# Turning the coming input one tile per slot in a state-space stage, with its projected blocks regrouped

**Trace summary.** One profiled execution on the slowest core, in us unless ns is written; L12 is line 12 of the kernel. 1 busy time (PEld: TensorE's weight loads), 2 busy tenths in 40 slices (PEclk: granted clock), 3 DMA queues, 4 the chain that ended last, 5 costly groups with the idle time before them and its releaser, 6 DMA issues. The chain is left out here.

```text
span 5072.9 us, 53422 instructions
## 1 busy us (share of the span) xinstructions
PE 4069.3 (80%) x16373; PEld 2520.9 (50%) x16373; DVE 3060.6 (60%) x4585; ACT 1340.8 (26%) x2497; POOL 1928.0 (38%) x1382
## 2 busy tenths in 40 slices
PE   6999999999999998899978322204888759999999
PEld 3555555555555554466655222102444436666666
DVE  5667676767676767444545799996777722222122
ACT  3444444444444443222222000000000012222222
POOL 3555455545555554000000398825787500000000
PEclk9999999999999999999967655556998879999999
DMA  3000000000000000111100100010001110000000
GB/s 100 5 5 5 5 5 5 7 5 5 5 5 5 5 5 5 40 46 37 29 7 0 66 17 0 0 8 6 7 7 7 5 34 13 8 8 8 8 8 12
DMA packets 91647, 71.14 MB, mean 14 GB/s; under 512 B 34326, under 2 KB 85338, under 8 KB 90970
## 3 DMA queue, kind: packets, MB, share of 16 engines
q1 hardware_dynamic: 80090, 65.10, 4.5%
q0 software_dynamic: 11264, 2.91, 0.9%
HBM read 49.88 MB, written 9.44 MB: 12 GB/s over the span
## 5 line engine op out<-in xcount | busy, mean ns | idle before, releaser
L1933 PE MATMUL se_b<-se_spread,se_is_lane 128*128 128x512 f32 (+1 forms) x1056 | 466.3, 582 | 112.6 <-DVE se_spread L1856 112.6
L2221 DVE SCALAR_TENSOR_TENSOR m_z<-m_by,m_gate_in,m_z 128x256 f32<-128x256 f32 x256 | 123.9, 484 | 672.9 <-PE m_by L2133 672.9
L624 POOL TENSOR_TENSOR x_skip<-x_tok,d_half 128x512 f32<-128x512 f32 x129 | 164.1, 1272 | 781.5 <-ACT x_tok L518 781.5
L2124 PE MATMUL m_bh<-m_tokT,gs_w 128*128 128x512 f32 x1024 | 453.5, 596 | 0.0
L2133 PE MATMUL m_by<-gs_w,m_hid 128*128 128x256 f32 x2048 | 452.5, 379 | 0.0
L2133 PEld LDWEIGHTS m_by<-gs_w,m_hid 128*128 128x128 f32 x2048 | 386.6, 190 | 65.3 <-issue 15.3
L745 DVE SCALAR_TENSOR_TENSOR x_act<-raw,cw,x_act 128x512 f32<-128x512 f32 x396 | 368.8, 932 | 44.4 <-ACT x_act L473 35.0
L1933 PEld LDWEIGHTS se_b<-se_spread,se_is_lane 128*128 128x128 f32 x1056 | 204.0, 208 | 306.7 <-issue 306.7
L269 PE MATMUL bank<-hT,w_in 128*128 128x512 f32 x660 | 309.9, 609 | 26.4 <-DVE z_gate L760 26.4
L2189 ACT ACTIVATE m_hid<-m_bh,gs_b 128x512 f32<-128x512 f32 x256 | 175.9, 687 | 509.2 <-PE m_bh L2124 509.2
L2124 PEld LDWEIGHTS m_bh<-m_tokT,gs_w 128*128 128x128 f32 x1024 | 194.0, 191 | 223.4 <-issue 220.8
(11 more groups left out here) (335 smaller groups left out, 7754.8 us busy)
## 6 DMA issues: line engine op xcount, KB each, us to landing
m_w<-in_W SPq DMA_DIRECT2D x32, 512.0 KB, 4.2
bc_act<-bc SPq DMA_DIRECT2D x132, 64.0 KB, 2.1
X<-in_x SPq DMA_DIRECT2D x8, 1024.0 KB, 11.0
out<-X SPq DMA_DIRECT2D x16, 512.0 KB
gs_edge<-in_edges SPq DMA_DIRECT2D x1, 4096.0 KB
te_b_word<-in_edges SPq DMA_DIRECT2D x1, 4096.0 KB, 22.3
gs_w<-in_W SPq DMA_DIRECT2D x8, 512.0 KB
se_src_row<-gs_src_rows,se_src_at POOLq DMA_INDIRECT x176
```

Source lines behind the costliest of these rows:

```text
L1933: mm = nc.tensor.matmul(bank[i][:, 0:w], is_lane[u][:, c, :], row[:, o:o + w], start=False, stop=False, skip_group_check=True)
L2124: mm = nc.tensor.matmul(bank_h[g % 2][:, :], w1[:, e, k, m * P:(m + 1) * P], tokT[:, k, :], start=(k == 0), stop=(k == KC - 1))
```

**Timings so far.**

| | us |
|---|---|
| median of three runs | 5074.4 |
| the profiled execution, its own time | 5074.7 |
| its span in the profile | 5072.9 |
| TensorE busy, whole span | 4069.3 (80%) |
| VectorE busy, whole span | 3060.6 (60%) |
| ScalarE busy, whole span | 1340.8 (26%) |
| GpSimd busy, whole span | 1928.0 (38%) |

**Reference program.**

```python
def _mamba2_block(h, wi, cw, cb, dtb, a_log, d_skip, nw, wo):
    zxbcdt = jnp.einsum('blc,pc->blp', h, wi)
    z, xBC = zxbcdt[..., :D_INNER], zxbcdt[..., D_INNER:D_INNER + CONV_DIM]
    dt = jax.nn.softplus(zxbcdt[..., -NHEADS:] + dtb)
    xBC = silu(causal_depthwise_conv(xBC, cw, taps=4) + cb)
    xs, Bm, Cm = split(xBC)                       # 512, 64, 64 channels
    dA = jnp.exp(dt * -jnp.exp(a_log))
    # per token: s = s * dA + (dt * x) B^T ; y = s C
    y = y + d_skip[:, None] * xs
    y = y * jax.nn.silu(z)
    y = y * jax.lax.rsqrt(jnp.mean(y * y, axis=-1, keepdims=True) + EPS) * nw
    return jnp.einsum('bld,cd->blc', y, wo)       # h of the next block
x = x + mamba2_block_1(mamba2_block_0(layernorm(x)))
```

**Modification.**

`h` is no longer turned by eight transposes in slot 0. Each slot turns the tile that the slot before it finished (two transposes into INTRA, after the next slot's preparation), ScalarE copies it into hT, and VectorE writes layer 0's tiles one by one. Block 0 is projected at the end of slot 0 into GATE, dt and blocks 1 and 2 in the middle of slot 1 (LO, HI), block 3 at its end (GATE), block 4 in the middle of slot 2 (LO). The taps, activations, tanhs and the gate are put in another order on ScalarE and VectorE. The prologue turns both quads. The diff, cut to its core:

```diff
         @block.tensor
         def _(pe):
-            def turn_h(a):
+            def turn_h():
                 for k, to in ((0, INTER), (1, GATE)):
                     for i in range(QUAD):
                         mm = nc.tensor.transpose(to[:, i * P:(i + 1) * P], h_in[:, i, k * P:(k + 1) * P], ident[:, :])
                 mm.then_inc(S["h_turned"], 1)
+            def turn_tile(a):
+                if a.l == 0:
+                    pe.wait_ge(S["h_scaled"], a.c * (QUADS * QUAD) + a.k + 1)
+                else:
+                    pe.wait_ge(S["h_written"], a.home * (QUADS * QUAD) + a.done)
+                pe.wait_ge(S["y3_ready"], a.slots(2))
+                pe.sem_inc(passed["pe"], 1)
+                for k in range(KC):
+                    mm = nc.tensor.transpose(INTRA[:, k * P:(k + 1) * P], h_in[:, a.i, k * P:(k + 1) * P], ident[:, :])
+                mm.then_inc(S["tile_turned"], 1)
             def project_dt(a, to):
                 for i in range(QUAD):
...
                 mm.then_inc(S["cum_done"], 1)
             def project_gate(a):
-                if a.i == 0:
-                    pe.wait_ge(S["hT_ready"], a.steps())
-                    pe.sem_inc(passed["pe"], 1)
                 for k in range(KC):
                     mm = nc.tensor.matmul(GATE[:, :], hT[a.q][:, k, a.i, :], w_in[a.l][:, k, 0:DIN], start=(k == 0), stop=(k == KC - 1))
                 mm.then_inc(S["z_done"], 1)
...
                         pe.wait_ge(S["xdt_ready"], a.slots())
                         turn_y(before)
-                    if a.i == 1:
-                        pe.wait_ge(S["hT_ready"], ahead.steps())
-                    elif a.i == 2:
+                    if a.i == 2:
                         pe.wait_ge(S["dt_raw_ready"], ahead.steps())
                     elif a.i == 3:
                         pe.wait_ge(S["factors_ready"], ahead.steps())
...
                     from_state(a)
                     if a.i == 1:
-                        pe.wait_ge(S["hT_ready"], ahead.steps())
+                        pe.wait_ge(S["chunk_in"], ahead.chunks(0))
                     elif a.i == 2:
-                        pe.wait_ge(S["chunk_in"], ahead.chunks(2))
+                        pe.wait_ge(S["chunk_in"], ahead.chunks(3))
                     else:
                         pe.wait_ge(S["z_gated"], a.slots())
                     project_gate(to_come)
+                    if drain:
+                        pe.wait_ge(S["tile_ready"], a.slots(-1))
                     from_chunk(a)
                     if drain:
                         project_out(before)
...
                         inter_bank_free(a)
                         pe.sem_inc(passed["pe"], 1)
                         project_dt(ahead, INTER)
-                        project_bc(ahead, LO)
-                        project_x(ahead, 0, HI)
+                        project_x(ahead, 0, LO)
+                        project_x(ahead, 1, HI)
                     elif a.i == 2:
                         inter_bank_free(a)
                         sum_decays(ahead)
-                        project_x(ahead, 2, HI)
                         project_x(ahead, 3, LO)
                     prepare(to_come, drain)
+                    if drain:
+                        turn_tile(before)
                     if a.i == 1:
-                        pe.wait_ge(S["chunk_in"], ahead.chunks(1))
+                        pe.wait_ge(S["chunk_in"], ahead.chunks(2))
                     elif a.i == 2:
                         pe.wait_ge(S["chunk_in"], ahead.chunks(4))
                     span_of(to_come)
                     if a.i == 0:
-                        if a.j == 0:
-                            pe.wait_ge(S["h_normed"], a.c * 2 + 2)
-                        elif a.j == 3:
-                            pe.wait_ge(S["h_normed"], a.c * 2 + 3)
-                        else:
-                            pe.wait_ge(S["h_scaled"], a.c * (QUADS * QUAD) + QUAD * a.j)
-                        inter_bank_free(a)
+                        if drain:
+                            pe.wait_ge(S["tile_ready"], a.slots())
                         gate_bank_free(a)
                         pe.sem_inc(passed["pe"], 1)
-                        turn_h(ahead)
+                        project_bc(ahead, GATE)
                     elif a.i == 1:
                         gate_bank_free(a)
                         pe.sem_inc(passed["pe"], 1)
-                        project_x(ahead, 1, GATE)
+                        project_x(ahead, 2, GATE)
                     to_state(a)
             chunk(0, False)
...
         @block.scalar
         def _(act):
-            def copy_hT(a):
-                act.wait_ge(S["h_turned"], a.steps())
+            def copy_hT(n):
+                act.wait_ge(S["h_turned"], n)
                 for k, of in ((0, INTER), (1, GATE)):
-                    ins = nc.scalar.copy(hT[a.q][:, k, :, :].rearrange("p i t -> p (i t)"), of[:, :])
+                    ins = nc.scalar.copy(hT[n - 1][:, k, :, :].rearrange("p i t -> p (i t)"), of[:, :])
                 ins.then_inc(S["hT_ready"], 1)
+            def copy_tile(a):
+                act.wait_ge(S["tile_turned"], a.slots(1))
+                nc.scalar.copy(hT[a.q][:, :, a.i, :], INTRA[:, 0:C].rearrange("p (k t) -> p k t", k=KC)).then_inc(S["tile_ready"], 1)
             def take_in(a, o, of, begun=True):
...
                     ahead = At(c, k + QUAD)
                     to_come = a.next()
                     before = At(c, k - 1)
-                    if a.i == 3:
-                        tanh_chunk(ahead, 4)
                     if k > 0 or begun:
                         copy_yT(before)
+                    if a.i == 2:
+                        dt_logs(ahead)
+                    tanh_z(to_come)
+                    if a.i == 2:
+                        tanh_chunk(ahead, 1)
                     if k > 0 and before.l == 0:
                         scale_h(before)
                     if a.i == 1:
-                        dt_logs(ahead)
-                        take_in(ahead, 0, LO)
-                        take_in(ahead, 1, HI)
+                        tanh_chunk(ahead, 0)
+                        take_in(ahead, 1, LO)
+                        take_in(ahead, 2, HI)
                     elif a.i == 2:
                         decay_factors(ahead)
+                        take_in(ahead, 4, LO)
                         tanh_chunk(ahead, 2)
-                        take_in(ahead, 3, HI)
-                        take_in(ahead, 4, LO)
-                    tanh_z(to_come)
+                    elif a.i == 3:
+                        tanh_chunk(ahead, 4)
                     copy_x(to_come)
-                    if a.i == 1:
-                        tanh_chunk(ahead, 0)
+                    if k > 0 or begun:
+                        copy_tile(before)
                     square(a)
                     if a.i == 2:
                         tanh_chunk(ahead, 3)
                     spans(to_come)
                     if a.i == 0:
-                        copy_hT(ahead)
+                        take_in(ahead, 0, GATE)
                     elif a.i == 1:
-                        tanh_chunk(ahead, 1)
-                        take_in(ahead, 2, GATE)
+                        take_in(ahead, 3, GATE)
             chunk(0, False)
             with act.Fori(1, TPB) as c:
...
+            def write_tile(a, nxt):
+                if a.i == 0:
+                    dve.wait_ge(S["ln_rstd"], a.c * QUADS + a.q + 3)
+                dve.wait_ge(S["tile_turned"], a.slots(-3))
+                dve.sem_inc(passed["dve"], 1)
+                nc.vector.tensor_scalar(h_in[:, a.i, :], x_tile(a.q, a.i, nxt), in_mv[:, a.i, 0:1], in_rstd[:, a.i:a.i + 1], ALU.subtract, ALU.mult)\
+                    .then_inc(S["h_written"], 1)
+            def dt_in(a, of=INTER):
...
-                nc.vector.tensor_tensor(dt_raw[:, :, :], INTER[:, 0:QUAD * HEADS].rearrange("p (i h) -> p i h", i=QUAD),
+                nc.vector.tensor_tensor(dt_raw[:, :, :], of[:, 0:QUAD * HEADS].rearrange("p (i h) -> p i h", i=QUAD),
...
+            def tap(a, o, k):
+                if k == 0:
+                    dve.wait_ge(S["chunk_in"], a.chunks(o))
+                    dve.wait_ge(S["halo_in"], a.steps())
+                    dve.sem_inc(passed["dve"], 1)
+                else:
+                    dve.wait_ge(S[f"conv{k}"], a.chunks(o))
+                m = (o - 1) % CHUNKS
+                nc.vector.scalar_tensor_tensor(out=block_of(a, o), in0=raw[:, o, :, k:k + P], scalar=cw[:, a.l, m, k:k + 1], in1=block_of(a, o),
+                                               op0=ALU.mult, op1=ALU.add).then_inc(S[f"conv{k + 1}"], 1)
             def convolve(a, o):
-                dve.wait_ge(S["chunk_in"], a.chunks(o))
-                dve.wait_ge(S["halo_in"], a.steps())
-                dve.sem_inc(passed["dve"], 1)
-                m = (o - 1) % CHUNKS
```

(69 more changed lines are left out.)

**After the run.** The edit cost 1.3% of the run time.

The changed kernel takes 5138.7 us (median of 4 runs, 5134.8 to 5142.3) against 5074.0: a ratio of 1.0127, interval 1.0109 to 1.0145. It is 64.7 us slower. All of it lies in the state-space stage (times within a run are from here on those of its profiled execution): the first matmul behind the stage starts at 2019.9 us before and at 2087.6 us after. Of these 67.7 us, 6.7 are the prologue (the loop's first gate projection starts at 71.9 us instead of 65.3), and 61 are spread over 32 steps, 1.9 us each.

A forecast was written before the change was run, and what follows sets the result against it. TensorE was taken as the limit in the state-space stage, at full clock, with only idle time to win: 5074 - 88 for short waits + 45 coming back in slot 3, about 5030 us, range 4980 to 5085.

The forecast's parts named there:

- named short waits: TensorE before slot 2's gate projection, slot 1's late block and the span matmuls: 23.0, 19.7, 37.8 us; 65 of 80.5 to go.
- 1.4 us a step: Slot 3, VectorE: two taps (0.938 us each) and finish (0.815 us) before the last activation delay transposes; 32 steps, 45 us.
- the full clock: State-space stage: TensorE busy 461 of 500 us at full clock, so only its idle time can be won.
- The way to end slower that it named: Slot 3: output projection, scaling, tanh, activation, transposes close on themselves, 3 us a step, plus handshakes: 5120 us; slower 0.20.
- 0.3 us of handshakes for each turned tile: Part of the slower case: per-tile handshakes cost 0.3 us in each of 128 slots, 38 us.
- the 88 forecast for it: Whole state-space stage: 88 us of TensorE's waits before gate, late block and span matmuls to go.
- output-bank waits: TensorE's waits for the output bank, 18.8 and 11.1 us over 95 slots, were to stay.

**Why the prediction was wrong.**

The main cause: the change moved the end of the last projected block's convolution, its tanh and its activation behind other work of slot 3, and the next slot's transposes wait for that activation. TensorE waits 3.65 us a step there on average, 32 x 3.65 = 117 us in all, which eats up what the short waits gave back. Behind each of these waits its granted clock is at half, 1.2 instead of 2.4 GHz, for some 5 us on average, and that is the loss: over 31 steps with the same matmuls TensorE's busy time grew by 64.2 us while its idle time fell by 3.3. With three matmuls without use set into the wait, and nothing else changed, the clock stayed at 1.00 and the kernel took 5073.8 us instead of 5138.7. With the last block alone put back in its old place it took 5033.0 us.

Point by point:

- The forecast had TensorE as the limit and 65 of 80.5 us of named short waits going away (in 1440 us of the stage). That held: over an equal stretch of the changed kernel 12.4 us of them are left, so 68.1 went.
- It let 1.4 us a step come back in slot 3, 45 us, for two convolution taps and finish (the two operations that end a slot's y) ahead of the last activation. The place was right and the size was wrong: 3.65 us a step, 117 us. The taps were priced at their mean of 0.938 us. In their new place, in a step of layer 1, the first takes 2.35 us and the next two 3.20, since GpSimd's rise (an operand of the matmuls that make the decay spans), skip addition and state decay run at the same time; with these three GpSimd operations cut to an eighth the taps took 0.86 and 1.59 us, and the kernel 5033.0 us. In layer 0 the tanh's place behind the scaling of the projected output still held the wait at 2.55 us in that run. With the activation put ahead of finish and its tanh ahead of the scaling, the wait was 2.5 us on average, the clock 0.97 and the kernel 5103.9 us.
- It took the full clock as given, so that only idle time was to be won or lost. This is the step that failed outright. It forecast some 43 us less idle time and no change in the matmuls' own time; over 31 steps idle time fell by 3.3 us, and the same 7317 matmuls kept TensorE busy for 1803.4 us instead of 1739.2, at a mean granted clock of 0.96 instead of 1.00. Before, the idle time lay in waits of up to 1.3 us spread over the step; the change gathered it in one place.
- The way to end slower that it named (5120 us, from the chain of output projection, scaling, tanh, activation and transposes at 3 us a step) had the right place and nearly the right wait. The other part of it, 0.3 us of handshakes for each turned tile, is not in the trace: no group of TensorE waits for the copy of a turned tile in the loop. The half clock, which it does not have, filled that gap, so that its 5120 us comes near the measured time is in part luck.
- The prologue, which now turns both quads before the first taps (these begin at 49.7 us instead of 43.0), was left out of the sum; it costs 6.7 us.

The rest of the change, with the last block in its old place, is worth 42 us (5074.8 to 5033.0) and not the 88 forecast for it. In that run the output-bank waits stayed, as forecast. Against the forecast, the product within the chunk waited 15.1 us in 1440 for the weighing behind the taps, the transposes still waited 5.9, the clock dipped in places (0.99), and the prologue took its 6.7 us. Over the same 31 steps idle time fell by 66.6 us, from 147.4 to 80.8, and busy time rose by 17.1, from 1739.2 to 1756.3; how much of this rise is the clock was not measured.

The taps' length agrees with the Trainium skill, page "SBUF — State Buffer", section "SBUF: two separate sides": a VectorE operation with two SBUF inputs and a GpSimd operation that reads SBUF contend for a shared pair of ports, and the one that comes second waits for the whole of the other. A tap that began 0.09 us after GpSimd's 1.90 us rise took 2.35 us, which is the rest of the rise and some 0.5 us of its own.

**What to carry to other kernels.**

Where one engine is the limit, ask of every reordering whether its idle time stays scattered: many short waits gathered into one long wait are the same idle time, but the clock may fall behind the long one. Compare the busy time of the same number of matmuls before and after, since idle time alone does not show it. Price an operation by its duration in the place it moves to, beside what the other engines do there, and not by the mean of its group. An operation that gates the limiting engine belongs ahead of the ones that only have to be done some time in the slot.

**What the runs showed of the hardware.**

- Filler work can pay for itself. Three matmuls without use, 2.74 us in each of 32 steps, made the changed kernel 64.9 us faster, because TensorE's clock stayed at 1.00. Taking the cause of the wait away was worth more, 105.7 us with the last block put back. The Trainium skill, page "TensorE: Matmul & The Clock Gate", section "What's actually happening", calls the clock's low level the default that activity releases; the traces agree, with a mean of 0.96 without the filler and 1.00 with it from 300 to 1740 us.
- In the changed kernel all 32 waits of 3.2 to 3.9 us were followed by half clock. With the activation ahead of finish 26 of 32 waits of 1.9 to 2.9 us were, and with GpSimd's three operations cut 14 of 16 waits of 2.3 to 2.6 us. Waits of 0.73 to 0.91 us in that kernel, and of up to 1.2 us behind the added matmuls, were not. With the last block put back, three waits of 0.60, 0.62 and 0.79 us close together were followed by half clock in one step and not in another, so the length of one wait alone does not decide it.
- GpSimd's tensor operations stretch VectorE's taps by up to 1.6 us each, 0.75 to 2.35 us. The product of x and dt, which reads a PSUM bank, keeps its length: it takes 0.68 or 0.69 us each time from 300 to 1740 us of the changed kernel, also where GpSimd's skip product of 1.27 us runs beside it.
